# Stacks of query and key parts: copied from SBUF to SBUF, part by part, in place of a copy in DRAM

## The chip, the cores and the metric

The kernel runs on the 8 cores of one Trainium2 chip. The metric is the time in microseconds of the slowest core. There is no communication between the cores.

## The reference

One post-norm transformer layer on `x` of shape (4, 2048, 256), 16 heads of 16 features. Attention is block-local with windows of 128 tokens, plus scores between 64 global tokens (every 32nd); positions outside the window are not masked, they have a score of 0 and take part in the softmax. Then a gated feed-forward part with a token shift.

```python
q = (x @ wq.T + bq).reshape(B, S, H, D)      # the same for k, v
loc = einsum('bnihd,bnjhd->bnihj', qw, kw) * scale          # inside each window of 128
scores[:, n, :, :, n, :] = loc                              # everything else stays 0
scores[:, gi, :, gi] += einsum('bihd,bjhd->bihj', q[:, gi], k[:, gi]) * scale
out = softmax(scores) @ v @ wo.T + bo
x = layernorm(x + out)
xr = mu_r * x + (1 - mu_r) * x_prev;  xk = mu_k * x + (1 - mu_k) * x_prev
x = layernorm(x + sigmoid(xr @ W_r.T) * (relu(xk @ W_k.T)**2 @ W_v.T))
```

## The kernel before, in words

Each core has half a sequence of one batch: 1024 tokens, which are 8 windows (w) of 128 and 4 chunks (c) of 2 windows.

**Units and parts.** A unit U = 2c + kind is the projection of one chunk, for queries (kind 0) or keys (kind 1). To keep float32 exactness with bf16 matmuls, each projection is cut into three bf16 parts: `first_part` (L891, ScalarE, semaphore `part1`), `rest_of` (L1108, VectorE), `second_part` (L901, ScalarE, `part2`), `third_part` (L1125 on VectorE or L1475 on GpSimd, `parts_done[kind]`). All three stand in the tile `parts`, four units deep, [128 partitions, 3, 512] bf16: 1 KB in a partition for each part. The 128 partitions are 16 features of a head by 8 heads.

**Stacks.** The scores need a layout with the features of a head on the partitions and the heads in the free dimension: a stack of 96 partitions, six blocks ("rows" in the code) of 16 partitions with 8 KB in each. Queries have their parts in the order 0,1,2,0,1,0 and keys in an order by which each row multiplies the right part, so one matmul of 96 contraction rows sums six products of parts. There are three stacks of each kind in use (`NSTACK`), so chunk 3 has the tiles of chunk 0. Partitions 96 and 97 carry the negative maxima (`load_maxima`, from `mT`) and ones.

**How a stack is filled.** `store_parts` (L362) waits for all three parts and copies them, 384 KB in 1 KB pieces, to `parts_dram`. `load_stack` (L368) waits until that copy has landed (`parts_out`), and for chunk 3 also for `t_mm`, and then issues three DMAs (L376), whose targets are 48, 32 and 16 partitions (384, 256, 128 KB), with 8 KB contiguous in each partition on both sides. One semaphore `stack_in[c]` counts all six DMAs of a chunk.

**Order.** Every engine has an order written out by hand. All DMAs but one are issued by SyncE (SP), strictly in the order of its program: initial loads; stores 0 and 1; `w_o`; stacks of units 0 and 1; two small stores of global maxima (L408), store 2, a wait for the small stores, the load of `cor` (L412); stack 2; store 3; `load_maxima(0)`; `x_tok`; small ones; stack 3 (L423); and so on; then for c = 2 and 3: stores 2c, 2c+1, `load_maxima(2c-2)`, stacks 2c and 2c+1, `load_maxima(2c-1)` (L433 to L439); at the end the output. `load_maxima(w)` waits for ScalarE's `maxima_copy(w)` (L951).

TensorE works in steps s = 0 to 8. In step s it does `scores(s, 0..3)` (L616, matmul L630; the first of each chunk, at s = 0, 2, 4, 6, waits for `stack_in`), the transposed scores of window s-1 (L634), `max_transposed(s)`, the values of window s-1, the transposes and output projection of window s-2, and the feed-forward matmuls (`gate` from step 5 on). ScalarE in step s begins with `gate_tanh(s-5)` (L977, L985), then `normal1(s-3)`, then the exponentials of window s-1 (L944) and the copies of what TensorE transposed. Before the first `gate_tanh` it waits for all of `parts_out` (L983), because `th`, its output, stands in the bytes of `parts`. In the same way `first_part` of units 4 to 7 waits for the store of the unit that had the slot before (L895).

Of the kernel before, what the change touches and what calls it, by code (L numbers as in the profile page):

```python
# [43 lines left out]
COR = NV + HEADS  # L44

RUNS = [[(0, 3), (0, 2), (0, 1)], [(0, 3), (1, 2), (2, 1)]]
SROWS = 6 * HEAD
MPART = 2
TROWS = SROWS + MPART  # L50
# [18 lines left out]
def slot(kind, part):  # L69

    return 2 - part if kind else part
# [8 lines left out]
def build(nc, xT, xoT, x_tok, x_row, xgT, wq, wk, wv, wo, wr, wk2, wv2, bqk, bv, bo, mu_rk, keep, out):  # L80
    f32, bf16, f32r = mybir.dt.float32, mybir.dt.bfloat16, mybir.dt.float32r
    ALU, ACT, AX = mybir.AluOpType, mybir.ActivationFunctionType, mybir.AxisListType

    parts_dram = nc.dram_tensor("parts_dram", (NCH, 2, 3, 128, KC * CT), bf16, kind="Internal").ap()
    cor_dram = nc.dram_tensor("cor_dram", (GOWN, COR), f32, kind="Internal").ap()
    vrest_dram = nc.dram_tensor("vrest_dram", (NW, NV), f32, kind="Internal").ap()
    out_win = out.rearrange("(w p) f -> w p f", p=WIN)
# [2 lines left out]
    with ctx:  # L90
# [6 lines left out]
        def sem(name):  # L97
            return ctx.enter_context(nc.semaphore(name))
# [177 lines left out]
        w_in = dict(q=wq_in, k=wk_in, v=wv_in)  # L276
        N_ROW, N_FFN = 3, 4

        parts_out = [sem(f"parts_out{p}") for p in range(NPARTS)]
        stack_in = [sem(f"stack_in{p}") for p in range(NCH)]  # L280
        neg_out, neg_in, cor_out, cor_in = sem("neg_out"), sem("neg_in"), sem("cor_out"), sem("cor_in")
        vr_out, vrest_in = sem("vr_out"), [sem(f"vrest_in{p}") for p in range(2)]
        m_in = sem("m_in")
# [60 lines left out]
        @block.sync  # L344
        def _(sp):
            sp.dma_start(W["q"][:, :, :], wq).then_inc(wq_in, 16)
            sp.dma_start(W["k"][:, :, :], wk).then_inc(wk_in, 16)
            sp.dma_start(b_col[:, :, :], bqk).then_inc(b_in, 16)
            sp.dma_start(x_sb[:, 1, :, :], xT[1]).then_inc(x_in[1], 16)
            sp.dma_start(xg_sb[:, :, :], xgT).then_inc(g_in, 16)  # L350
            sp.dma_start(W["v"][:, :, :], wv).then_inc(wv_in, 16)
            sp.dma_start(bv_row[:, :], bv.partition_broadcast(128)).then_inc(bv_in, 16)
            sp.dma_start(xo_sb, xoT).then_inc(xo_in, 16)
            for c in range(2, NCH):
                sp.dma_start(x_sb[:, c, :, :], xT[c]).then_inc(x_in[c], 16)

            sp.wait_ge(ones_done, 1)
            for p in range(NSTACK):
                sp.dma_start(stack[p][1][SROWS:TROWS, :, :],
                             ones[:, :].unsqueeze(1).broadcast_to([MPART, HEADS, CT])).then_inc(ones_in, 16)  # L360

            def store_parts(U):  # L362
                c, kind = divmod(U, 2)
                sp.wait_ge(parts_done[kind], c + 1)
                sp.dma_start(parts_dram[c, kind].rearrange("s p t -> p s t"), parts[:, U % NPARTS, :, :]
                             ).then_inc(parts_out[U % NPARTS], 16)

            def load_stack(U):  # L368
                c, kind = divmod(U, 2)

                sp.wait_ge(parts_out[U % NPARTS], 16 * (U // NPARTS + 1))
                if c >= NSTACK:
                    sp.wait_ge(t_mm, NG * CW * (c - NSTACK + 1))
                row = 0
                for s, n in RUNS[kind]:
                    sp.dma_start(stack[c % NSTACK][kind][HEAD * row:HEAD * (row + n), :, :].rearrange("p h t -> p (h t)"),  # L376
                                 parts_dram[c, kind, s:s + n].rearrange("s (d h) t -> (s d) (h t)", d=HEAD)
                                 ).then_inc(stack_in[c], 16)
                    row += n

            sp.dma_start(bo_row[:, :], bo.partition_broadcast(128)).then_inc(row_in, 16)
            sp.dma_start(h_x[:, :], x_row).then_inc(row_in, 16)
            sp.dma_start(keep_sb[:, :], keep).then_inc(row_in, 16)
            sp.dma_start(mu[:, :, :], mu_rk).then_inc(ffn_in, 16)
            def load_maxima(w):

                c, j = divmod(w, CW)
                sp.wait_ge(mT_sb, w + 1)
                for part in range(MPART):
                    sp.dma_start(stack[c % NSTACK][0][SROWS + part:SROWS + part + 1, :, WIN * j:WIN * (j + 1)],  # L390
                                 mT[HEADS * part:HEADS * (part + 1), w % 2, :]).then_inc(m_in, 16)

            def load_vrest(n):

                windows = (slice(0, CW), slice(CW, NW))[n]
                sp.dma_start(vrest[:, windows, :].rearrange("p w f -> p (w f)"),
                             vrest_dram[windows].rearrange("w f -> (w f)").partition_broadcast(128)
                             ).then_inc(vrest_in[n], 16)

            store_parts(0)  # L400
            store_parts(1)
            sp.dma_start(W["o"][:, :, :], wo).then_inc(wo_in, 16)
            load_stack(0)
            load_stack(1)

            sp.wait_ge(g_max, 1)
            for g in range(KC):
                sp.dma_start(cor_dram[:, NV + HB * g:NV + HB * (g + 1)], g_neg[GOWN * g:GOWN * (g + 1), :]).then_inc(neg_out, 16)  # L408
            store_parts(2)
            sp.wait_ge(neg_out, 16 * KC)  # L410
            sp.wait_ge(cor_zero, 1)
            sp.dma_start(cor[0:WIN:GAP, :, NV:COR], cor_dram[:, NV:COR].rearrange("(w r) f -> r w f", r=GPW)  # L412
                         ).then_inc(neg_in, 16)
            load_stack(2)
            store_parts(3)
            load_maxima(0)
            sp.dma_start(xt_sb[:, :, :], x_tok[:, 0:XW, :]).then_inc(xt_in[0], 16)

            sp.wait_ge(g_row, 1)
            sp.dma_start(cor_dram[:, 0:NV], g_out[:, :]).then_inc(cor_out, 16)  # L420
            sp.wait_ge(vr_done, 2)
            sp.dma_start(vrest_dram, vr_sb[:, :]).then_inc(vr_out, 16)
            load_stack(3)  # L423
            sp.wait_ge(cor_out, 16)
            sp.dma_start(cor[0:WIN:GAP, :, 0:NV], cor_dram[:, 0:NV].rearrange("(w r) f -> r w f", r=GPW)
                         ).then_inc(cor_in, 16)
            sp.wait_ge(vr_out, 16)
            load_vrest(0)
            load_maxima(1)
            load_vrest(1)  # L430
            for k in ("k2", "r", "v2"):
                sp.dma_start(W[k][:, :, :], W_DRAM[k]).then_inc(ffn_in, 16)
            for c in range(2, NCH):  # L433
                store_parts(2 * c)
                store_parts(2 * c + 1)
                load_maxima(2 * c - 2)
                load_stack(2 * c)
                load_stack(2 * c + 1)
                load_maxima(2 * c - 1)  # L439

            sp.wait_ge(x_bo_done, XW)
            sp.dma_start(xt_sb[:, :, :], x_tok[:, XW:NW, :]).then_inc(xt_in[1], 16)
            for w in range(2 * NCH - 2, NW):
                load_maxima(w)
            for w in range(NW):
                sp.wait_ge(o_done, w + 1)
                sp.dma_start(out_win[w], o_sb(w)).then_inc(y_out[w % NOUT], 16)
            for p in range(NOUT):
                sp.wait_ge(y_out[p], 16 * NW // NOUT)

        @block.tensor
        def _(pe):
# [163 lines left out]
            def scores(w, g):  # L616
                c, j = divmod(w, CW)
                if j == 0 and g == 0:
                    pe.wait_ge(stack_in[c], 16 * 2 * len(RUNS[0]))
                if w == 0 and g == 0:  # L620
                    pe.wait_ge(g_args, 1)

                upto(pe, smax_done, NG * w + g - 1)
                if g == 0:
                    upto(pe, mT_sb, w)
                q, k = stack[c % NSTACK]
                tok = slice(WIN * j, WIN * (j + 1))
                for i in range(GH):
                    h = GH * g + i
                    last = mm(S[:, g % 2, WIN * i:WIN * (i + 1)], q[0:SROWS, h, tok], k[0:SROWS, h, tok],  # L630
                              start=True, stop=True)
                last.then_inc(s_mm, 1)
# [244 lines left out]
        def _(act):  # L877
# [13 lines left out]
            def first_part(U):  # L891
                kind, p = U % 2, U % NPARTS
                act.wait_ge(qk_mm, U + 1)

                upto(act, parts_out[p], 16 * (U // NPARTS))  # L895
                for g in range(KC):
                    cols = slice(CT * g, CT * (g + 1))
                    fn(parts[:, p, slot(kind, 0), cols], proj_bank(U)[:, cols], ACT.Identity, bias=b_col[:, kind, g:g + 1]
                       ).then_inc(part1, 1)
# [77 lines left out]
            def gate_tanh(w):  # L977

                act.wait_ge(r_mm, w + 1)
                if w == 0:  # L980

                    for p in range(NPARTS):
                        act.wait_ge(parts_out[p], 16 * 2 * NCH // NPARTS)  # L983
                upto(act, v2_used, w - 1)
                fn(th[:, w % 2, :], r_bank(w)[:, 0:HID], ACT.Tanh, scale=0.5).then_inc(th_done, 1)  # L985

# [691 lines left out]
```

## Time and profile before

| | |
|---|---|
| median of 3 runs | 147.54 us (145.33 to 148.81) |
| span of the slowest core in the profiled execution (core 3) | 144.0 us |
| that execution's own time | not listed; the lowest run lies 1.3 us and the median 3.5 us above the span |
| spans of the 8 cores | 135.6 to 144.0 us |
| TensorE busy | 115.2 us, 80% of the span |
| VectorE, GpSimd, ScalarE busy | 97.7, 76.3, 65.1 us |
| DMA moved | 17.30 MB in 9521 packets |
| chain that ended last | DMA 37%, TensorE 25%, VectorE 15%, SP's queue 9% |

How to read it: the span runs from the first to the last instruction of one core. The chain that ended last is followed back from the last instruction, each time to what released it; a share of it is time in which only that thing was under way.

### The profile page before, as it was taken

The numbers are of one execution on the slowest core, as the hardware profiler recorded it, in microseconds if no ns is written. First come the engines' busy times: TensorE is split into PE (matmuls) and PEld (weight loads), VectorE is DVE, ScalarE is ACT, GpSimd is POOL, SyncE is SP. The second block draws the span as 40 slices with busy tenths as digits, with TensorE's granted clock in tenths as the row PEclk, the third lists the DMA queues.
The fourth block names the chain that finished last, engine by engine and source line by source line (L and its number), as shares of the span: only waits on it lengthen the run. The fifth ranks groups of instructions, "written<-read, shape, count | busy, mean of one in ns | idle before, by whom it ended". The sixth has DMA issues, their size and how long they took to land.

```text
span 144.0 us, 2917 instructions; the slowest of 8 cores (135.6 to 144.0 us)
## 1 busy us (share of the span) xinstructions
PE 115.2 (80%) x997; PEld 90.7 (63%) x997; DVE 97.7 (68%) x215; ACT 65.1 (45%) x158; POOL 76.3 (53%) x167
## 2 busy tenths in 40 slices
PE   6799787059998619999977999926999999898940
PEld 4599466046396418986946978715868775676820
DVE  6858999244748506825978997523688847877982
ACT  3368507101029303245871745810665859182460
POOL 7926492800302206823486585752197859875282
PEclk9999999755589955559998699996899999999998
DMA  4979969949308948935982038992000010101113
GB/s 146 194 186 328 255 178 178 196 108 189 123 8 140 206 109 278 291 120 121 187 170 78 0 110 152 187 163 92 5 5 0 6 38 0 43 0 36 39 36 109
DMA packets 9521, 17.30 MB, mean 120 GB/s; under 512 B 1913, under 2 KB 6562, under 8 KB 8738
## 3 DMA queue, kind: packets, MB, share of 16 engines
q1 hardware_dynamic: 9362, 16.85, 49.1%
q10 hardware_dynamic: 144, 0.26, 0.5%
q8 instruction: 8, 0.13, 0.4%
q14 instruction: 7, 0.06, 0.2%
HBM read 12.76 MB, written 4.24 MB: 118 GB/s over the span
## 4 chain that ended last, share of the span: by engine, by line
DMA 37%; PE 25%; DVE 15%; SPq 9%; issue 5%; ACT 4%; POOL 2%; POOLq 0%; DVEq 0%
DMA stack0k<-parts_dram 12%; DMA parts_dram<-parts 8%; DMA stack1k<-parts_dram 6%; DMA stack2k<-parts_dram 6%; PE S L630 5%; DMA w_v<-wv 5%; SPq L376 4%; PE A L457 3%; PE V L457 2%; DVE rest L1271 2%; PE B L738 2%; PE A L468 2%; PE C L457 2%; SPq L390 2%; PE T L647 1%
## 5 line engine op out<-in xcount | busy, mean ns | idle before, releaser
L1134 DVE TENSOR_REDUCE smax<-S 128x4 f32<-128x512 f32 x32 | 21.0, 686 | 23.4 <-PE S L630 23.2
L944 ACT ACTIVATE pT<-T 128x512 f32<-128x512 f32 x32 | 17.7, 590 | 3.9 <-PE T L647 3.9
L630 PE MATMUL S<-stack0k,stack0q 96*128 96x128 bf16 x64 | 6.9, 258 | 9.5 <-DMA stack0k<-parts_dram 9.5
L1584 POOL CAST m_parts<-negm 128x16 bf16<-128x16 f32 x8 | 1.6, 196 | 23.7 <-DVE negm L1357 23.5
L630 PEld LDWEIGHTS S<-stack0k,stack0q 96*128 96x128 bf16 x64 | 5.0, 115 | 11.2 <-DMA stack0k<-parts_dram 10.2
L659 PE MATMUL V<-pT,va_all 128*32 128x128 f32 x256 | 10.8, 282 | 0.0
L1513 POOL TENSOR_TENSOR ve<-mv,eps 128x1 f32<-128x1 f32 x16 | 3.7, 234 | 13.4 <-DVE mv L1313 11.5
L1523 POOL TENSOR_TENSOR rs<-ve,minus_half 128x1 f32<-128x1 f32 x16 | 9.2, 574 | 1.3
L457 PE MATMUL B<-w_o,attT 128*128 128x256 f32 x32 | 8.9, 400 | 0.3
L1058 ACT ACTIVATE av<-V 128x512 f32<-128x512 f32 x8 | 4.8, 598 | 9.1 <-PE V L659 9.1
L1569 POOL TENSOR_TENSOR x_bo<-xt_sb,bo_row 128x256 f32<-128x256 f32 x8 | 6.0, 747 | 5.4 <-DMA xt_sb<-x_tok 5.4
L659 PEld LDWEIGHTS V<-pT,va_all 128*32 128x32 f32 x256 | 6.4, 111 | 3.8 <-issue 2.7
L457 PE MATMUL A<-rest,w_k 128*128 128x256 f32 (+1 forms) x40 | 8.1, 345 | 0.7 <-DVE rest L1271 0.7
L1547 POOL TENSOR_TENSOR t_rest<-vrest,e_zero 128x272 f32<-128x272 f32 x8 | 5.6, 700 | 5.2 <-DMA vrest<-vrest_dram 5.2
L457 PEld LDWEIGHTS A<-rest,w_k 128*128 128x128 f32 x40 | 6.4, 190 | 2.0 <-DVE rest L1271 1.3
L630 PE MATMUL S<-stack1k,stack1q 96*128 96x128 bf16 x32 | 3.5, 266 | 4.5 <-DMA stack1k<-parts_dram 4.5
L647 PE MATMUL T<-stack0q,stack0k 98*128 98x128 bf16 x64 | 6.4, 243 | 0.8 <-ACT pT L944 0.7
L1553 POOL TENSOR_TENSOR other<-t_rest,t_cor 128x272 f32<-128x272 f32 x8 | 6.6, 830 | 0.6
L457 PEld LDWEIGHTS B<-w_o,attT 128*128 128x128 f32 x32 | 5.4, 189 | 2.5 <-issue 2.0
L457 PE MATMUL C<-w_r,xr 128*128 128x256 f32 x20 | 6.4, 451 | 0.1
L1307 DVE TENSOR_TENSOR y<-B,x_bo 128x256 f32<-128x256 f32 x8 | 3.3, 417 | 4.6 <-PE B L457 4.6
L972 ACT ACTIVATE rest<-A 128x512 f32<-128x512 f32 (+1 forms) x5 | 2.6, 512 | 8.2 <-PE A L457 8.2
(230 smaller groups left out, 339.0 us busy)
## 6 DMA issues: line engine op xcount, KB each, us to landing
parts_dram<-parts SPq DMA_DIRECT2D x8, 384.0 KB, 4.3
x1T<-xoT SPq DMA_DIRECT2D x1, 1024.0 KB, 10.6
xt_sb<-x_tok SPq DMA_DIRECT2D x2, 512.0 KB, 7.4
out<-parts SPq DMA_DIRECT2D x8, 128.0 KB, 1.7
vrest<-vrest_dram SPq DMA_DIRECT2D x1, 816.0 KB, 6.8
x_sb<-xT SPq DMA_DIRECT2D x3, 256.0 KB, 10.5
stack0q<-parts_dram SPq DMA_DIRECT2D x2, 384.0 KB, 5.6
stack0k<-parts_dram SPq DMA_DIRECT2D x2, 384.0 KB, 7.7
```

The lines of the kernel that those rows point to most:

```text
L376: sp.dma_start(stack[c % NSTACK][kind][HEAD * row:HEAD * (row + n), :, :].rearrange("p h t -> p (h t)"), parts_dram[c, kind, s:s + n].rear ...
L457: last = mm(dst, lhs(kc), rhs(kc), start=(kc == 0), stop=(kc == KC - 1))
L630: last = mm(S[:, g % 2, WIN * i:WIN * (i + 1)], q[0:SROWS, h, tok], k[0:SROWS, h, tok], start=True, stop=True)
L647: last = mm(T[:, g % 2, WIN * i:WIN * (i + 1)], k[0:TROWS, h, tok], q[0:TROWS, h, tok], start=True, stop=True)
L659: last = mm(V[32 * i:32 * (i + 1), WIN * g:WIN * (g + 1)], va_all[:, w, VW * h:VW * h + 32], pT[:, w % 2, h, :], start=True, stop=True)
L944: fn(pT[:, t % 2, GH * n:GH * (n + 1), :], T[:, n % 2, :].rearrange("p (h q) -> p h q", h=GH), ACT.Exp, scale=SCALE).then_inc(exp_done, 1)
L1058: fn(av[:, :], V[:, :], ACT.Copy).then_inc(av_sb, 1)
L1134: v.tensor_reduce(smax[:, w % 2, GH * n:GH * (n + 1)], S[:, n % 2, :].rearrange("p (h k) -> p h k", h=GH), AX.X, ALU.max, negate=True).the ...
L1523: scale = g_.tensor_tensor(rs[:, p, :], ve[:, p, :], minus_half[:, :], ALU.pow)
L1547: chain.link(g_.tensor_tensor(t_rest[:, :].rearrange(h3, h=HEADS), vrest[:, t, :].rearrange(h3, h=HEADS), ez, ALU.mult))
L1553: g_.tensor_tensor(other[:, p, :], t_rest[:, :], t_cor[:, :], ALU.add).then_inc(other_done, 1)
L1569: g_.tensor_tensor(x_bo[:, w % 2, :], xt_sb[:, w % XW, :], bo_row[:, :], ALU.add).then_inc(x_bo_done, 1)
```

## The change

`parts_dram`, `store_parts` and `parts_out` go. For each unit, six DMAs copy from `parts` in SBUF straight to the stack in SBUF, one for each block of 16 partitions: 128 source partitions with 1 KB each go to 16 partitions with 8 KB each. The DMAs of one part are issued when that part is ready: three blocks hold part 0, two part 1, one part 2. Each unit has a semaphore of its own (`stack_in[c][kind]`). What waited for the stores waits for the stacks: `first_part` of units 4 to 7, and the first `gate_tanh`. `w_o` is now loaded after the stacks of units 0 and 1, no longer before.

```diff
-RUNS = [[(0, 3), (0, 2), (0, 1)], [(0, 3), (1, 2), (2, 1)]]
+STACK_ROWS = [[(0, 3, 5), (1, 4), (2,)], [(2, 4, 5), (1, 3), (0,)]]
+NSLOT = sum(len(rows) for rows in STACK_ROWS[0])
...
-        parts_out = [sem(f"parts_out{p}") for p in range(NPARTS)]
-        stack_in = [sem(f"stack_in{p}") for p in range(NCH)]
+        stack_in = [[sem(f"stack_in{c}{k}") for k in "qk"] for c in range(NCH)]
...
-            def store_parts(U):
+            def load_part(U, part, ready):
+
                 c, kind = divmod(U, 2)
-                sp.wait_ge(parts_done[kind], c + 1)
-                sp.dma_start(parts_dram[c, kind].rearrange("s p t -> p s t"), parts[:, U % NPARTS, :, :]
-                             ).then_inc(parts_out[U % NPARTS], 16)
+                sp.wait_ge(*ready)
+                for row in STACK_ROWS[kind][part]:
+                    sp.dma_start(stack[c % NSTACK][kind][HEAD * row:HEAD * (row + 1), :, :].rearrange("p h t -> p (h t)"),
+                                 parts[:, U % NPARTS, slot(kind, part), :]).then_inc(stack_in[c][kind], 16)
 
             def load_stack(U):
                 c, kind = divmod(U, 2)
 
-                sp.wait_ge(parts_out[U % NPARTS], 16 * (U // NPARTS + 1))
                 if c >= NSTACK:
                     sp.wait_ge(t_mm, NG * CW * (c - NSTACK + 1))
-                row = 0
-                for s, n in RUNS[kind]:
-                    sp.dma_start(stack[c % NSTACK][kind][HEAD * row:HEAD * (row + n), :, :].rearrange("p h t -> p (h t)"),
-                                 parts_dram[c, kind, s:s + n].rearrange("s (d h) t -> (s d) (h t)", d=HEAD)
-                                 ).then_inc(stack_in[c], 16)
-                    row += n
+                load_part(U, 0, (part1, KC * (U + 1)))
+                load_part(U, 1, (part2, U + 1))
+                load_part(U, 2, (parts_done[kind], c + 1))
...
-            store_parts(0)
-            store_parts(1)
-            sp.dma_start(W["o"][:, :, :], wo).then_inc(wo_in, 16)
             load_stack(0)
             load_stack(1)
+            sp.dma_start(W["o"][:, :, :], wo).then_inc(wo_in, 16)
...
-            store_parts(2)
...
-            store_parts(3)
...
             for c in range(2, NCH):
-                store_parts(2 * c)
-                store_parts(2 * c + 1)
                 load_maxima(2 * c - 2)
...
-                    pe.wait_ge(stack_in[c], 16 * 2 * len(RUNS[0]))
+                    for kind in range(2):
+                        pe.wait_ge(stack_in[c][kind], 16 * NSLOT)
...
-                upto(act, parts_out[p], 16 * (U // NPARTS))
+                if U >= NPARTS:
+                    act.wait_ge(stack_in[(U - NPARTS) // 2][kind], 16 * NSLOT)
...
-                    for p in range(NPARTS):
-                        act.wait_ge(parts_out[p], 16 * 2 * NCH // NPARTS)
+                    for c in (NCH - 2, NCH - 1):
+                        for kind in range(2):
+                            act.wait_ge(stack_in[c][kind], 16 * NSLOT)
```

## Rows read from the trace of the kernel before

**Rows 1.** The page, busy time of each engine, share of the span and instructions.

```profile
PE 115.2 (80%) x997; PEld 90.7 (63%) x997; DVE 97.7 (68%) x215; ACT 65.1 (45%) x158; POOL 76.3 (53%) x167
```

**Rows 2.** The timeline of PE, the four first scores of a chunk: start, us, instruction, [idle before <-releaser].

```profile
30.24 1.03 PE L630 MATMUL S<-stack0k,stack0q 96*128 96x128 bf16 x8 [5.60 <-DMA stack0k<-parts_dram]
...
53.46 1.04 PE L630 MATMUL S<-stack1k,stack1q 96*128 96x128 bf16 x8 [4.45 <-DMA stack1k<-parts_dram]
...
76.60 0.62 PE L630 MATMUL S<-stack2k,stack2q 96*128 96x128 bf16 x8 [1.99 <-DMA stack2k<-parts_dram]
...
98.44 0.97 PE L630 MATMUL S<-stack0k,stack0q 96*128 96x128 bf16 x8 [3.92 <-DMA stack0k<-parts_dram]
```

**Rows 3.** The chain that ended last, chunks 0, 1 and 3: start, us, what.

```profile
21.74 8.46 DMA stack0k<-parts_dram
...
44.12 9.29 DMA stack1k<-parts_dram
...
89.03 9.36 DMA stack0k<-parts_dram
```

**Rows 4.** The same chain, the six issues of chunk 2.

```profile
64.91 0.56 SPq L376
...
65.51 0.42 SPq L376
65.98 0.42 SPq L376
...
66.44 0.42 SPq L376
66.90 0.42 SPq L376
67.36 9.19 DMA stack2k<-parts_dram
```

**Rows 5.** DMAs of those six issues: KB each, median us from issue to landing.

```profile
stack2q<-parts_dram SPq DMA_DIRECT2D x1, 384.0 KB, 5.2
stack2q<-parts_dram SPq DMA_DIRECT2D x1, 256.0 KB, 5.8
stack2q<-parts_dram SPq DMA_DIRECT2D x1, 128.0 KB, 6.4
...
stack2k<-parts_dram SPq DMA_DIRECT2D x1, 384.0 KB, 8.0
stack2k<-parts_dram SPq DMA_DIRECT2D x1, 256.0 KB, 8.7
...
stack2k<-parts_dram SPq DMA_DIRECT2D x1, 128.0 KB, 9.2
```

**Rows 6.** Windows of core 3; the last columns are PEclk, DMA share, GB/s.

```profile
16.00:18.00 2.00, 1.79 (x14) 1.49 (x12) 2.00 (x5) 1.08 (x2) 1.41 (x2) 1.00 0.98 306
...
67.20:76.00 8.80, 7.01 (x90) 5.55 (x89) 7.38 (x14) 6.08 (x15) 6.20 (x15) 1.00 0.97 194
...
94.50:98.40 3.90, 0.01 (x3) 0.00 (x0) 0.54 (x2) 0.60 (x1) 1.75 (x5) 1.00 0.96 189
```

**Rows 7.** The timeline of SP: issues ahead of the first and the last stacks.

```profile
11.85 0.35 SPq L384 DMA_DIRECT2D mu<-mu_rk  x1
...
83.36 0.38 SPq L365 DMA_DIRECT2D parts_dram<-parts  x1
83.79 1.13 SPq L390 DMA_DIRECT2D stack2q<-mT  x2
85.02 2.21 SPq L376 DMA_DIRECT2D stack0q<-parts_dram  x3
```

**Rows 8.** The timeline of DVE: the third parts of units 0 and 1.

```profile
12.08 1.47 DVE L1129 TENSOR_TENSOR parts<-rest,parts 128x512 bf16<-128x512 f32 x2
```

**Rows 9.** The timeline of ACT: `maxima_copy(4)` and the first `gate_tanh`.

```profile
82.09 0.27 ACT L951 ACTIVATE mT<-S 32x128 bf16<-32x128 bf16 x1 [0.43 <-PE S L755]
...
88.86 0.38 ACT L985 ACTIVATE parts<-C 128x256 f32<-128x256 f32 x1
```

More of the change, by code:

```diff
@@ L82, in build @@
     ALU, ACT, AX = mybir.AluOpType, mybir.ActivationFunctionType, mybir.AxisListType
-    parts_dram = nc.dram_tensor("parts_dram", (NCH, 2, 3, 128, KC * CT), bf16, kind="Internal").ap()
     cor_dram = nc.dram_tensor("cor_dram", (GOWN, COR), f32, kind="Internal").ap()
```

## The prediction

> **What bounds the kernel now.** I read the busy times first. TensorE is busy for 115.2 of 144.0 us and nothing else comes near [rows 1], so the 29 us in which it waits are what a transfer can give or take. Then the idle gaps of TensorE by releaser: the four first scores of a chunk stand behind a stack, for 5.60, 4.45, 1.99 and 3.92 us, 16.0 us together [rows 2]. The chain says the same from the other side: the last key stack of each chunk is on it [rows 3, 4]. So the stacks bound four places of the kernel, and between them TensorE works through a list in fixed order. A shift of one of these four starts moves all behind it, until a gap takes it up. Last I read what a stack transfer is limited by. In a stretch in which loads to all 128 partitions run, 306 GB/s pass at a DMA share of 0.98; while the stacks of chunk 2 are filled, the share is 0.97 and only 194 GB/s pass [rows 6]. The DMA engines are occupied but slow, so the targets, or how the bytes are spread, slow them, not the lack of work.
>
> **The price of a narrow copy.** The six DMAs of chunk 2 start at 64.91, 65.51, 65.98, 66.44, 66.90 and 67.36 [rows 4]; adding the time to landing [rows 5] they land at 70.1, 71.3, 72.4, 74.4, 75.6 and 76.5. In the queue each lands behind the one ahead, so the steps are their prices: 384 KB to 48 partitions 2.1 us (190 GB/s), 256 KB to 32 partitions 1.2 us twice (220 GB/s), 128 KB to 16 partitions 1.1 and 1.0 us (120 to 135 GB/s). The first, 5.2 us after its issue, has some 3.1 us that are not transfer: start and receipt. The pair of stacks thus is 3.1 + 8.5 = 11.6 us from its first issue. The narrow copy is the dearest per byte, and its step is too small rather than too large, since its first pieces start while the copy ahead still has engines at work.
>
> The change makes every copy a narrow one, 128 KB to 16 partitions, six for a unit. I call the price of one r. Below it is bounded by SP's issue, 0.42 us each [rows 4], and by the fastest rate seen, 128 KB at 306 GB/s = 0.43 us [rows 6]; the nearest row is the 16-partition copy of before, 1.0 to 1.1 us, and with the missing head start I take r = 1.2 us. Above, a copy that also reads SBUF, in pieces of 1 KB and not of 8, may be dearer; I allow 1.5 us.
>
> The Trainium skill (SBUF — State Buffer, Door 1: The DMA port swizzle) gives a mechanism for the slow narrow copies: the DMA side of SBUF has 16 ports, and four neighbouring partitions share one, so 16 neighbouring partitions reach 4 of the 16. By its figure of 435 GB/s for 16 ports, my estimate from that page is 109 GB/s for such a copy, or r = 1.2 us. Here the trace agrees in direction, 120 to 135 GB/s against 220 for twice as many partitions [rows 4, 5].
>
> **The change, place by place.** A pair of stacks now costs 3.1 + 12 x 1.2 = 17.5 us from its first issue (before: 11.6), a single one 6 x 1.2 = 7.2 us of transfer in place of 4.3.
>
> Chunk 0. The stores and their round trip go. SP is free at 12.2 [rows 7], part 0 of unit 0 is there, and the last part of unit 1 at 13.55 [rows 8], before SP gets to it. Landing at 12.2 + 17.5 = 29.7, and up to 1 us more for the initial loads still in the queue: 30.2, where it is now at 30.2 [rows 2, 3]. The gain of the round trip is eaten by the dearer copies: 0.
>
> Chunk 1. The query stack has slack (its issue stays behind the small stores). The key stack is issued in the same place after the same waits, and is what TensorE waits for [rows 2, 3]: + 2.9 us.
>
> Chunk 2. The stores are issued while SP waits for the maxima anyway, so their removal is worth nothing here; the loads start at 64.9 as before. 17.5 - 11.6 = + 5.9 us, with no cover, since TensorE waits already. Scores(4) starts at 76.6 + 8.8 = 85.4.
>
> Chunk 3. Before, the maxima of window 4 stood behind the store of unit 7: issued at 83.79 [rows 7], though the copy that they wait for ended at 82.36 [rows 9]. That is 1.4 us gained. The last part of unit 7 comes behind ten other copies now. First issue of the stacks at 82.36 + 1.2 + 8.8 = 92.4; the pair 17.5, and 0.9 for the delays that this pair has already (13.4 us from 85.02 to 98.39 where chunk 2 had 11.6 [rows 3, 7]). Landing at 110.8.
>
> The new wait. The first `gate_tanh` is at the head of ScalarE's step 5, at 88.86 [rows 9]. It waited for the stores, which had landed; now it waits for the stacks of chunk 3. Queued behind it on ScalarE are `normal1(2)`, all exponentials of window 4 and the copies of step 5. TensorE gets through scores(5) and two of four transposed scores, then stands; VectorE and GpSimd follow. So step 5, which until now ran beside the transfer, comes after it. From `gate_tanh` to the end of TensorE's step 5 at 94.5 it is 5.6 us [rows 6, 9]. Scores(6) starts at 110.8 + 5.6 = 116.4, before at 98.4 [rows 2]: + 18.0 us. The 3.9 us that TensorE idled before scores(6) [rows 6] are taken up in this number.
>
> At no cost: six more issues per chunk at 0.42 us (under the transfer, as r is larger); `w_o` behind the stacks (used some 20 us later); the waits of `first_part` for units 4 to 7 (stack 0 lands near 30 and ScalarE needs it past 41); 9.4 MB less DRAM traffic, which the rest of the queue uses only between the stacks. If SP stalled at the issues, only maxima behind them would be late, which queue behind the same copies anyway. From 98.4 on nothing touches a stack transfer, so the remaining 45.6 us move as a block. TensorE's clock falls in long waits; before it was at half speed in parts of these stretches too, and I leave the two against each other.
>
> Sum: 0 + 2.9 + 5.9 + (18.0 - 8.8) = 18 us. The span goes from 144.0 to 162. The median of the runs is 3.5 us above the span, so 165.5; I say 165. As a formula in r the sum is 42 r - 32.5: 9.5 us at 1.0, 18 at 1.2, 22 at 1.3, and nothing at 0.77.
>
> **Rivals.** *The copies are not slow* (the other side). What makes the stacks slow would be the reading of DRAM in 8 KB pieces, not the 16 partitions; SBUF to SBUF would run at SP's 0.42 us an issue. For it: no copy of before has SBUF on both sides and any size, so no row excludes it. Against it: 48, 32 and 16 partitions read the same DRAM layout, and have different rates. Then the wait at chunk 0 goes (-5.6), chunk 1 wins 4.3 - 2.5 = 1.8, chunk 2 its 2.0, and at chunk 3 the stacks land at 92.6 without the shifts: 3.7 us after `gate_tanh`, scores(6) at 98.2, -0.2. Together -9.6: 138 us. It decides at r under 0.77.
>
> The Trainium skill (DMA: Bandwidth & Descriptors, Why small descriptors are slow (HBM only)) says that transfers between SBUF and SBUF don't suffer from small descriptors as those with HBM do. That speaks for this rival; it would give the same 138 us if piece size were what decides.
>
> *The engines run ahead.* Neighbouring copies in SP's order go to blocks of different place; if an engine begins the next while the last is stalled, r is about 0.85, and the sum + 3: 151 us. For it: 256 KB to 32 partitions has 0.6 us per 16. Against it: there different engines have different targets from the start, while a 16-partition copy has all in one block.
>
> *Dearer copies.* Reading and writing SBUF at once: r = 1.5, + 30 us, 178 us. For it I have no row, against it none.
>
> *The new wait costs nothing*, as ScalarE's work is done by then: scores(6) at 110.8, + 12.4, 160 us. Against it: the exponentials of window 4 are behind it in program order.
>
> **Chances.** The forecast (r from 1.0 to 1.35 with the new wait): 0.62. Run ahead: 0.13. Not slow: 0.10. Dearer: 0.12. No new wait: 0.03. The range that leaves out some 2 in 10 is 152 to 175 us: r from 0.87 to 1.4. A measurement of this kernel tells about 2% (3 us). Faster by more: 0.10 (the first rival). Within: 0.05 (the run-ahead case at its fast end). Slower: 0.85.
>
> **What would show it.** The landing steps of the six copies of a unit: 1.2 us each, so 7.2 for a unit. A GB/s of some 110 at full DMA share while stacks are filled. Scores(0) near 30, scores(2) near 56, scores(4) near 85, scores(6) near 116. ScalarE idle ahead of the first `gate_tanh` for over 10 us with a stack as releaser, and TensorE idle ahead of `x1_transposed(2)` or the transposed scores, not ahead of scores(6). Wrong it is if copies land 0.8 us or less apart, or if ScalarE passes `gate_tanh` unheld.

## The result, and the profile after

The changed kernel takes 152.81 us (median of 5 runs, 151.17 to 154.25), the kernel before 147.54 us: a ratio of 1.045, 95% interval 1.038 to 1.052. It is slower, as forecast, but by 5.3 us and not by 18. Its profiled execution took 152.73 us with a span of 151.0. Some executions of every version show a lower clock on a die and run a few per cent longer; a ratio with an interval leaves them out, while medians and ratios of medians include them.

The forecast was worked out on core 3, so here is core 3 of the changed kernel (span 149.6 us): the first scores of chunks 0, 1 and 2, and what TensorE waits for in step 5, in the form of [rows 2].

```profile
28.13 1.01 PE L622 MATMUL S<-stack0k,stack0q 96*128 96x128 bf16 x8 [4.31 <-issue]
...
50.16 1.01 PE L622 MATMUL S<-stack1k,stack1q 96*128 96x128 bf16 x8 [3.30 <-issue]
...
76.37 1.01 PE L622 MATMUL S<-stack2k,stack2q 96*128 96x128 bf16 x8 [4.55 <-issue]
...
99.96 0.69 PE L720 MATMUL A<-ident,x_sb 128*128 128x128 f32 x2 [8.66 <-ACT x_sb L984]
...
105.72 0.62 PE L622 MATMUL S<-stack0k,stack0q 96*128 96x128 bf16 x8
```

The first three gaps are still those of the stacks. "issue" stands where the profile names no releaser; that it names none because TensorE now waits on two semaphores in turn is my reading. The fourth gap of [rows 2] has gone from its place: scores(6) starts with no idle time at all, and 8.66 us of idle time stand six microseconds earlier, released by ScalarE. ScalarE's timeline says what held it, to be read beside [rows 9]:

```profile
83.15 0.27 ACT L944 ACTIVATE mT<-S 32x128 bf16<-32x128 bf16 x1 [0.59 <-PE S L747]
...
99.03 0.39 ACT L979 ACTIVATE parts<-C 128x256 f32<-128x256 f32 x1 [9.15 <-DMA stack0k<-parts]
99.31 0.59 ACT L984 ACTIVATE x_sb<-y,shift,rs 128x256 f32<-128x256 f32 x1
```

The first `gate_tanh`, at 88.86 before, stands at 99.03 with 9.15 us of waiting for the key stack of chunk 3. The new wait bites as forecast.

SP's timeline, against [rows 7]:

```profile
11.26 3.83 SPq L366 DMA_DIRECT2D stack0q<-parts  x6
15.13 3.72 SPq L366 DMA_DIRECT2D stack0k<-parts  x6
...
41.47 3.75 SPq L366 DMA_DIRECT2D stack1k<-parts  x6
...
61.59 3.75 SPq L366 DMA_DIRECT2D stack2q<-parts  x6
65.38 3.71 SPq L366 DMA_DIRECT2D stack2k<-parts  x6
...
83.45 1.12 SPq L387 DMA_DIRECT2D stack2q<-mT  x2
84.68 4.30 SPq L366 DMA_DIRECT2D stack0q<-parts  x6
```

An issue of such a copy takes 3.75 / 6 = 0.62 us with the gap behind it, where one from DRAM took 0.46 with the gap and 0.42 without [rows 4]. The first and the last landing of the pair of chunk 2, on the same core (KB each, us from issue to landing):

```profile
stack2q<-parts SPq DMA_DIRECT2D x1, 128.0 KB, 3.3
...
stack2k<-parts SPq DMA_DIRECT2D x1, 128.0 KB, 7.8
```

The first lands at 61.6 + 3.3 = 64.9, the twelfth, issued near 68.5, at 76.3, and scores(4) starts at 76.37. Eleven steps in 11.4 us: 1.04 us for each copy of 128 KB to 16 neighbours, 126 GB/s. From the first issue to scores(4) it is 14.8 us (before: 11.7 [rows 2, 4]). The middle of the stretch in which the pair is filled, in the columns of [rows 6]:

```profile
64.00:76.00 12.00, 7.42 (x100) 5.78 (x98) 9.01 (x19) 6.18 (x16) 7.72 (x20) 1.00 1.01 113
```

A DMA share of 1.01 at 113 GB/s, where it was 0.97 at 194: the engines are fully occupied with 58% of the rate. (126 GB/s is the bytes of eleven copies over the time between landings, 113 is what the profile counts in this window.)

The places of the forecast, in us from the span's start:

| | scores(0) | scores(2) | scores(4) | gate_tanh(0) | scores(6) | end |
|---|---|---|---|---|---|---|
| core 3 before | 30.2 | 53.5 | 76.6 | 88.9 | 98.4 | 144.0 |
| core 3 after | 28.1 | 50.2 | 76.4 | 99.0 | 105.7 | 149.6 |
| forecast | 30.2 | 56.4 | 85.4 | 110.8 | 116.4 | 162 |
| median of 8 cores, before | 30.3 | 51.6 | 74.1 | 86.9 | 94.6 | 138.5 |
| median of 8 cores, after | 27.9 | 49.4 | 75.3 | 98.3 | 105.4 | 149.3 |

The last two lines say something that the slowest core hides. In the profiled executions the median core became 10.8 us slower, the slowest 7.0; the 5.3 us are between the medians of all executions. Before, the cores lay between 135.6 and 144.0 us; after, between 147.1 and 151.0.

### The profile page after: what moved, and what is told of

Same layout as the page of the kernel before. It is cut to its first block, busy times and chain, and to the rows that moved or that the text cites. A ratio compares the mean times of both kernels' runs of the same rounds, so it can differ in the third digit from the quotient of the medians.

```text
span 151.0 us, 2936 instructions; the slowest of 8 cores (147.1 to 151.0 us)
## 1 busy us (share of the span) xinstructions
PE 117.7 (78%) x997; PEld 92.1 (61%) x997; DVE 98.0 (65%) x215; ACT 65.3 (43%) x158; POOL 76.1 (50%) x167
## 4 chain that ended last, share of the span: by engine, by line
PE 35%; DVE 22%; DMA 15%; issue 9%; SPq 9%; ACT 5%; POOL 2%; POOLq 0%; DVEq 0%; ACTq 0%
SPq L366 5%; DMA stack0k<-parts 4%; DMA stack0q<-mT 4%; DMA cor_dram<-g_out 4%; PE A L459 4%; PE T L639 3%; PE B L448 3%; PE S L622 3%; PE V L448 3%; DMA x_sb<-xT 3%; PE V L651 3%; PE C L459 3%; PE A L448 3%; DVE smax L1128 3%; PE C L448 2%
## 5 line engine op out<-in xcount | busy, mean ns | idle before, releaser
L651 PE MATMUL V<-pT,va_all 128*32 128x128 f32 x256 | 11.5, 295 | 0.0
L720 PE MATMUL A<-ident,x_sb 128*128 128x128 f32 x14 | 3.3, 325 | 9.1 <-ACT x_sb L984 9.0
L448 PE MATMUL B<-w_o,attT 128*128 128x256 f32 x32 | 9.5, 421 | 0.3
L1252 DVE SCALAR_TENSOR_TENSOR parts<-parts,C 128x256 f32<-128x256 f32 x4 | 1.7, 414 | 10.0 <-PE C L448 10.0
L622 PE MATMUL S<-stack0k,stack0q 96*128 96x128 bf16 x64 | 6.3, 242 | 2.3 <-issue 2.3
L448 PEld LDWEIGHTS B<-w_o,attT 128*128 128x128 f32 x32 | 5.9, 204 | 2.8 <-issue 2.3
L720 PEld LDWEIGHTS A<-ident,x_sb 128*128 128x128 f32 x14 | 1.6, 163 | 9.5 <-ACT x_sb L984 9.2
L622 PE MATMUL S<-stack2k,stack2q 96*128 96x128 bf16 x32 | 3.5, 264 | 4.9 <-issue 4.9
L639 PEld LDWEIGHTS T<-stack0q,stack0k 98*128 98x128 bf16 x64 | 4.6, 109 | 4.0 <-DMA stack0q<-mT 1.8
```

The costliest lines, as they stand in the source:

```text
L448: last = mm(dst, lhs(kc), rhs(kc), start=(kc == 0), stop=(kc == KC - 1))
L639: last = mm(T[:, g % 2, WIN * i:WIN * (i + 1)], k[0:TROWS, h, tok], q[0:TROWS, h, tok], start=True, stop=True)
L651: last = mm(V[32 * i:32 * (i + 1), WIN * g:WIN * (g + 1)], va_all[:, w, VW * h:VW * h + 32], pT[:, w % 2, h, :], start=True, stop=True)
L720: last = tr(x1T_bank(w)[:, 128 * kc:128 * (kc + 1)], x1[:, w, 128 * kc:128 * (kc + 1)], ident[:, :])
```

## The experiments

**Which part of it is the new wait?** Two theories. A: the wait for chunk 3 ahead of `gate_tanh` costs most of what is lost. B: the transfers are the loss, and the wait stands where TensorE would idle anyway. Two kernels, one without the wait and one with nothing but it.

The first keeps the direct copies. `th` (and `u` beside it) stands in the bytes of `parts` that belong to units 4 and 5, so the wait for chunk 2 is what these two need. (The output of windows 2 and 3 stands in the bytes of unit 6, but it is written behind scores(6), which waits for chunk 3.)

```diff
-                    for c in (NCH - 2, NCH - 1):
-                        for kind in range(2):
-                            act.wait_ge(stack_in[c][kind], 16 * NSLOT)
+                    for kind in range(2):
+                        act.wait_ge(stack_in[NCH - 2][kind], 16 * NSLOT)
```

> The changed kernel, but the first gate_tanh waits for the stacks of chunk 2 only, whose slots of parts hold the bytes that it writes. Theory A (the wait for chunk 3 costs most of what the change lost): step 5 runs beside the transfer again, ScalarE passes gate_tanh near 89 us, and TensorE waits ahead of scores(6) until the stacks land near 99; scores(6) comes about 6 us earlier than in the changed kernel, and the time is 146 to 148 us, that of the kernel before. Theory B (the transfer itself is the loss, the wait only stands where TensorE would idle anyway): 151 to 153 us, as the changed kernel.

Measured: 147.53 us, kernel before on the same chip 145.10, ratio 1.018 (1.007 to 1.029). On its slowest core ScalarE isn't held, and the idle time is back ahead of scores(6):

```profile
90.69 0.39 ACT L978 ACTIVATE parts<-C 128x256 f32<-128x256 f32 x1
```

```profile
100.47 1.01 PE L622 MATMUL S<-stack0k,stack0q 96*128 96x128 bf16 x8 [4.12 <-issue]
```

In the changed kernel scores(6) comes 6.7 us behind the end of the transfer; here step 5 runs beside the transfer, and scores(6) waits for its end. Against 1.045 for the changed kernel, the wait is worth 1.045 / 1.018 = 1.027, some 4 us, by the two intervals 2 to 6. A holds. The rest, 1.018, is what the transfers cost: 2.4 us over the kernel before between the medians, where A had expected the time of the kernel before.

The second kernel is the one before with the wait added.

```diff
                     for p in range(NPARTS):
                         act.wait_ge(parts_out[p], 16 * 2 * NCH // NPARTS)
+                    for c in (NCH - 2, NCH - 1):
+                        act.wait_ge(stack_in[c], 16 * 2 * len(RUNS[0]))
```

> The kernel before, with the copy in DRAM, but the first gate_tanh waits for the stacks of chunks 2 and 3 too. Theory A: ScalarE stands from 89 to 98 us on the slowest core, less on others, and scores(6) moves by 5 to 6 us: 152 to 153 us, as much as the whole change. Theory B: no more than 1 us over the kernel before.

Measured: 151.15 us, ratio 1.038 (1.029 to 1.048), 5.6 us on this chip. ScalarE's timeline on its slowest core:

```profile
97.85 0.38 ACT L987 ACTIVATE parts<-C 128x256 f32<-128x256 f32 x1 [9.74 <-DMA stack0k<-parts_dram]
```

The wait alone, with the transfers of before, slows the kernel almost as much as the whole change does. That is 1 us less than theory A had put, and far from the 1 us at most of B.

**Why is a copy slow: its target or its source?** Theory P: 16 neighbouring partitions as the target limit it. Theory S: SBUF as the source, or the 1 KB pieces. Each stack is filled in one kernel from DRAM but by six copies to 16 neighbours:

```diff
-RUNS = [[(0, 3), (0, 2), (0, 1)], [(0, 3), (1, 2), (2, 1)]]
+RUNS = [[(s, 1) for s in (0, 1, 2, 0, 1, 0)], [(s, 1) for s in (0, 1, 2, 1, 2, 2)]]
```

> The kernel before with each stack filled from DRAM by six copies of 16 neighbouring partitions in place of three of 48, 32 and 16. The same bytes, the same 8 KB pieces, only narrower targets and twelve issues for a pair. Theory P (16 neighbouring targets are what limits a narrow copy): the pair of chunk 2 takes 12 us or more of transfer in place of 8.7, at 105 to 130 GB/s, and the time is 3 x 3 + 2, about 10 us more: 155 to 160 us. Theory S (what costs in the changed kernel is SBUF as the source, or the 1 KB pieces): the pair stays at 9 us and the time within 2 us of before.

Measured: 153.03 us, ratio 1.054 (1.044 to 1.064). The chain has the last copy of chunk 2's pair, whose first issue is at 66.02:

```profile
66.02 0.58 SPq L376
...
71.56 8.39 DMA stack2k<-parts_dram
```

That is 13.9 us for the pair, against 11.7 before, and in the stretch 68 to 79 the rate is 135 GB/s at full share:

```profile
68.00:79.00 11.00, 7.45 (x100) 5.81 (x98) 9.05 (x19) 6.08 (x15) 6.82 (x17) 1.00 1.00 135
```

The source and the pieces of before, and the slowness of after. On the eight cores the pair takes 13.2 to 14.2 us from its first issue to scores(4). The time is 2 us under the expected range, and the rate a little over the expected 105 to 130 GB/s; in kind P is what is seen, and S falls.

In the other kernel the source and the pieces are those of the changed kernel, and the 16 targets lie six partitions apart. Both kinds of stack are permuted in the same way, so each product of scores is the same sum.

```diff
-                    sp.dma_start(stack[c % NSTACK][kind][HEAD * row:HEAD * (row + 1), :, :].rearrange("p h t -> p (h t)"),
+                    sp.dma_start(stack[c % NSTACK][kind][row:SROWS:6, :, :].rearrange("p h t -> p (h t)"),
```

> The changed kernel, but each copy goes to 16 partitions six apart (row, row + 6, ..., row + 90) in place of 16 neighbours, the same for queries and keys, so that the product is the same. Source, pieces, number of copies and waits are those of the changed kernel. Theory P: the copies are no longer limited by their targets but by SP's issues of 0.64 us: a pair in 8 us in place of 12.8, TensorE waits at scores(2) and scores(4) shrink by 1 to 4 us, gate_tanh is held for 5 us less, and the time is 140 to 145 us. Theory S: a pair stays at 12 to 13 us and the time at 151 to 154 us.

Measured: 139.51 us, ratio 0.961 (0.957 to 0.965), a little better than expected. The pair of chunk 3 in the chain of its slowest core:

```profile
76.52 0.58 SPq L366
...
82.80 1.19 SPq L366
84.04 2.33 DMA stack0k<-parts
```

9.9 us from the first issue to the landing. A copy lands 2.3 to 2.5 us after its issue (medians of the query and of the key stack), the last one 2.3: next to nothing queues any more, and twelve issues at 0.63 us with the gap are 7.5 of the 9.9 us. DMA share and rate while the pairs of chunks 2 and 3 are filled:

```profile
58.00:66.00 8.00, 7.59 (x94) 5.83 (x93) 5.72 (x15) 5.15 (x12) 3.51 (x12) 1.00 0.58 167
77.50:85.50 8.00, 5.57 (x58) 4.40 (x56) 6.25 (x14) 1.82 (x3) 4.17 (x12) 0.99 0.65 188
```

More bytes per second at 0.6 of the share than the changed kernel moves at full share. One slice changed this, with not one byte, copy or wait less.

A part of the gain comes back through TensorE's clock. On this core scores(4) starts behind 0.31 us of idle time, in the changed kernel's core 3 behind 4.55, and the eight matmuls differ:

```profile
67.76 0.61 PE L622 MATMUL S<-stack2k,stack2q 96*128 96x128 bf16 x8 [0.31 <-issue]
```

0.61 us against 1.01. The mean granted clock is 0.92 to 0.98 on the eight cores here and 0.86 to 0.89 in the changed kernel. So what the faster copies give and what the higher clock gives stand together in these some 12 us; no run separates them.

The fourth corner is spread targets from DRAM:

```diff
-RUNS = [[(0, 3), (0, 2), (0, 1)], [(0, 3), (1, 2), (2, 1)]]
+RUNS = [[(s, 1) for s in (0, 1, 2, 0, 1, 0)], [(s, 1) for s in (0, 1, 2, 1, 2, 2)]]
...
-                    sp.dma_start(stack[c % NSTACK][kind][HEAD * row:HEAD * (row + n), :, :].rearrange("p h t -> p (h t)"),
+                    sp.dma_start(stack[c % NSTACK][kind][row:SROWS:6, :, :].rearrange("p h t -> p (h t)"),
```

> The fourth corner: the copy in DRAM stays, six loads per stack, each to 16 partitions six apart. Theory P (neighbouring targets limit): the pair of chunk 2 takes under 9 us from its first issue where the loads to 16 neighbours took over 14, and the time is 138 to 143 us, below the kernel before, though the round trip through DRAM is kept. Theory S' (spreading helps only copies with SBUF or 1 KB pieces on the reading side): 150 us or more, as with neighbours from DRAM.

Measured: 139.14 us, ratio 0.969 (0.948 to 0.990). The pair of chunk 2 takes 10.2 to 10.8 us from its first issue to scores(4) on the eight cores: not under 9, as expected, but 3 us less than with neighbours. P again. The four corners, as ratios to the kernel before:

| six copies a stack | to 16 neighbours | to 16 partitions six apart |
|---|---|---|
| from DRAM | 1.054 | 0.969 |
| from SBUF, with the long wait | 1.045 | 0.961 |

The step from one column to the other is worth 8.5% of the kernel before, the step from one line to the other under 1%, less than the intervals allow to tell from nothing. In the lines, though, the gain of leaving out the round trip and the price of the wait cancel.

**Do the engines run ahead from one copy to the next?** A price of 1.04 us is less than the 1.2 that I took. In the changed kernel the order of the six copies in chunks 2 and 3 was set by hand, to 0, 2, 1, 3, 4, 5 in one kernel and to 0, 4, 1, 5, 2, 3 in the other; all six now wait for the third part, in both alike.

```diff
+ORDER = (0, 2, 1, 3, 4, 5)
...
+                if U >= 4:
+                    sp.wait_ge(part1, KC * (U + 1))
+                    sp.wait_ge(part2, U + 1)
+                    sp.wait_ge(parts_done[kind], c + 1)
+                    part_of = {row: part for part in range(3) for row in STACK_ROWS[kind][part]}
+                    for row in ORDER:
...
```

> The changed kernel, but the six copies of the units of chunks 2 and 3 are issued in the order of blocks 0, 2, 1, 3, 4, 5. Blocks 0 and 2, and 1 and 3, lie 32 partitions apart. 
> The same with the order 0, 4, 1, 5, 2, 3, in which no copy follows one to a block 32 partitions away, inside a unit and from unit to unit. Theory R: 14.7 us or less for a pair, and at least 1 us less than with the order 0, 2, 1, 3, 4, 5. Theory F: no difference between the two orders.

There is one execution of the first (154.39 us) and two of the second (151.10 and 155.96), too few for the time, so I read the transfer: from the first issue of chunk 2's pair to scores(4), on core 2, in the order 0, 2, 1, 3, 4, 5:

```profile
63.67 3.81 SPq L381 DMA_DIRECT2D stack2q<-parts  x6
```

```profile
78.67 1.01 PE L632 MATMUL S<-stack2k,stack2q 96*128 96x128 bf16 x8 [5.87 <-issue]
```

and in the order 0, 4, 1, 5, 2, 3:

```profile
57.72 3.81 SPq L381 DMA_DIRECT2D stack2q<-parts  x6
```

```profile
71.96 1.01 PE L632 MATMUL S<-stack2k,stack2q 96*128 96x128 bf16 x8 [4.52 <-issue]
```

15.0 and 14.2 us; the changed kernel's core 2 has 73.14 - 58.43 = 14.7. On all eight cores it is 14.9 to 15.0, 14.0 to 14.2 and 14.7 to 14.8, and nowhere do they overlap. So order counts, in the direction of R and against F, but by 0.8 us and not by the 1 us or more that I had set; the first order takes 15.0 where R asked for 15.6. That fits engines which run ahead a little into a copy with other targets. No run shows them doing so.

**Both cures, and the price of the wait once more.**

> Both cures together: targets six partitions apart, and the first gate_tanh waiting for chunk 2 alone. If the two costs add, it is faster than the spread kernel (139.5 us) by what ScalarE is still held there, 4.8 us on its slowest core: 135 to 137 us. If TensorE is the bound of step 5 by then, the wait has little left to give: 138 to 140 us.

Its edit is that of the spread kernel and that of the shorter wait. Measured: 134.43 us beside 145.21 for the kernel before, a ratio of medians of 0.926. It is 5.1 us below the spread kernel, which ran on another chip (the kernel before took 145.10 there). So the costs add.

> The kernel with targets six apart and the shorter wait once more, in more rounds, as its first runs gave no interval. If it is what it looked like: 133 to 136 us, a ratio of 0.92 to 0.94 to the kernel before. If the first runs flattered it: as the spread kernel with the long wait, 0.96.

134.08 us beside 145.22, a ratio of medians of 0.923. Neither set gave an interval, but the two agree and no run of either kernel overlaps: its slowest of both sets is 138.65 us, the fastest of the kernel before on these chips 142.42. This version beats both kernels.

> The changed kernel itself, on the same chip and beside the same runs of the kernel before as the next one. Theory A and B alike: a ratio of 1.04 to 1.05 to the kernel before.

> The changed kernel with the first gate_tanh waiting for chunk 2 alone, beside the changed kernel. Theory A (the wait for chunk 3 is most of the loss): 4 us or more under the changed kernel, within 2% of the kernel before. Theory B (it costs nothing of its own): within 1 us of the changed kernel.

The changed kernel: 153.98 us, a ratio of medians of 1.060, above the expected 1.04 to 1.05 and without an interval; its four executions lie between 150.40 and 155.18. With the shorter wait: 146.47 us, 1.017 (1.011 to 1.023), between 145.39 and 147.51. The two ranges don't overlap, so the wait costs time again. How much it costs, these few executions do not fix: 7.5 us between the medians, 5.0 between the fastest.

## Why the prediction was wrong in size

The direction and both mechanisms came out: narrow copies are dear, and the wait of `gate_tanh` puts step 5 behind the transfer. What failed is the size of two terms: the price of a pair of stacks (put at 17.5 us, 14.8 in chunk 2), and chunk 1, where the key stack was to cost 2.9 us more and scores(2) came 1.2 us earlier instead. The sum was over three times too large. The median of 152.81 us lies only 0.8 above the lower end of the forecast's range. By its own steps, on core 3:

| place | forecast | measured |
|---|---|---|
| chunk 0 | 0 | -2.1 |
| chunk 1 | +2.9 | -1.2 |
| chunk 2 | +5.9 | +3.1 |
| chunk 3 with the wait | +9.2 | +7.5 |
| behind scores(6) | 0 | -1.7 |
| sum | +18 | +5.6 |

**The price of a pair.** I put it at 3.1 + 12 x 1.2 = 17.5 us; it is 14.8. Two terms are off, and with one sign. r was 1.04, the row that I had (1.0 to 1.1) and not the 1.2 to which I raised it for a missing head start. The order experiment fits that the next copy has a head start here too. And the part that isn't transfer is 14.8 - 12 x 1.04 = 2.3 us, not 3.1. I had taken it from a copy of 384 KB into an idle queue, less the step that such a copy shows when others are ahead of it. The first direct copy lands 3.3 us after its issue, transfer included. (The 2.3 us are a remainder and not a start-up time: a whole copy to spread targets lands in 2.3.) Together that is 2.7 us in the pair of chunk 2. A pair stands in three of the four places, and was put too high in each, but not by the same amount: it took 28.13 - 11.26 = 16.9 us in chunk 0 and 99.03 - 84.68 = 14.4 in chunk 3, where I had 18.4.

**Chunk 0.** The start of the pair was 11.26 against my 12.2, 0.9 us earlier. The pair took 16.9 us, 1.1 less than the 17.5 and the half microsecond of queueing that I had assumed. So the change gave 2.1 us here and not 0. These 16.9 us are 2.1 more than the pair of chunk 2 took; that this is the queueing behind the initial loads is not shown.

**Chunk 1** is the step that missed in sign. From the key stack's first issue to scores(2) it was 10.2 us before (43.23 to 53.46 [rows 2]); it is 50.16 - 41.47 = 8.7 us now. I left the time that the transfer of before lost behind `x_tok` in place and added 7.2 - 4.3 to it. A single stack is 2.3 + 6 x 1.04 = 8.5 us, which is what is measured, with nothing for `x_tok`. `x_tok` itself lands 8.4 us after its issue before and 5.9 now. That this queueing went because the two transfers no longer compete is my reading; no run changed `x_tok` alone. And core 3 was the extreme: over the eight cores this stretch was 7.5 to 10.2 us before, median 8.5, and is 8.4 to 9.5 now, median 8.7. On the median core six narrow copies thus took the place of three wider ones almost for nothing.

**Chunk 3 and the wait.** `gate_tanh` was held until 99.0; between it and scores(6) are 6.7 us, where I had 5.6. The stretch runs at a lower clock. Step 5 and the remaining stretch on core 3, the kernel before first:

```profile
89.20:94.50 5.30, 5.23 (x68) 3.81 (x66) 3.30 (x9) 3.71 (x11) 2.88 (x7) 1.00 0.98 179
98.40:144.00 45.60, 38.02 (x316) 29.35 (x316) 33.30 (x82) 23.41 (x54) 28.96 (x67) 0.95 0.08 26
...
99.50:105.70 6.20, 5.74 (x53) 4.23 (x53) 0.84 (x2) 3.40 (x10) 0.00 (x0) 0.70 0.02 4
105.70:149.60 43.90, 36.39 (x320) 28.05 (x316) 33.77 (x84) 24.10 (x55) 30.73 (x72) 0.98 0.11 38
```

So a stretch at a lower clock that followed scores(6) before now stands ahead of it. Step 5 became dearer by 1.1 us and the rest cheaper by 1.7. A third place is easily missed, the time from scores(4) to the maxima of window 4, before and after:

```profile
76.60:82.40 5.80, 5.80 (x52) 5.51 (x52) 4.96 (x13) 2.85 (x8) 3.33 (x10) 0.71 0.01 3
...
76.37:83.40 7.03, 7.03 (x52) 6.63 (x52) 4.39 (x10) 2.43 (x8) 1.84 (x6) 0.55 0.00 0
```

TensorE is busy throughout and does the same 52 matmuls. Behind 1.99 us of idle time they took 5.8 us at a granted clock of 0.71, behind 4.55 us they take 7.0 at 0.55, which is 1.2 us more. The three together are + 0.6 us, so "I leave the two against each other" was good to that.

The pair here, 14.4 us against my 18.4, missed by more than the other two pairs. The 0.9 in it was a slip besides: the rows beside it, 13.4 against 11.6, give 1.8. In the changed kernel this pair has no delay over that of chunk 2, so neither number belongs there.

**No cost, rightly:** the `first_part` waits (ScalarE is not held by them), the later `w_o`. Six more issues came at 0.6 us each and not at 0.42; under a transfer of 1.04 us a copy this stayed hidden, in the spread kernel it is most of a pair's time.

**The rivals.** "The copies are not slow" (138 us) was put at 0.10, and falls: they are, by their target. "The engines run ahead" named 151 us and is close to the time, but not for its reason: it asked for r = 0.85, measured is 1.04, and the order is worth 0.8 us in a pair. My formula at r = 1.04 still gives 11.2 us, 5.6 too many: 3.1 of them stand in chunk 1, 0.9 in chunk 2, 0.2 in chunk 0 and 1.7 behind scores(6), and chunk 3 takes 0.3 back. "The new wait costs nothing" is refuted twice.

**What the whole is made of.** Six copies to neighbours in place of three wider ones: + 5.4% (1.054). The direct path in place of the round trip, with the short wait: 1.018 / 1.054, - 3.4%. The long wait: + 2.7%. Together 1.045, as it must be, since the factors are quotients of measured ratios; by the intervals each is good to about 1.5%. The intended gain is there, some 5 us, and was spent by the shape of the copies and by a wait that came with a shared buffer.

The Trainium skill (SBUF — State Buffer, Door 1: The DMA port swizzle) says that 16 neighbours reach 4 of 16 ports and that partitions such as 0 to 3 and 32 to 35 share one. The spread kernel agrees with the first: 167 and 188 GB/s where neighbours had 113. The order experiment agrees in sign with the second, by 0.8 us. By the page's figures such a copy is at most 109 GB/s, my estimate; measured are 126 GB/s from landing to landing in a row of twelve, and the measurement decides. Some overlap of neighbouring copies with other ports would explain it, which no run shows directly.

## What to carry to other kernels

Look at where a DMA into SBUF writes. Here a share near 1 at 113 GB/s, where other transfers of the same kernel reach 306, was the sign of crowded targets, and scattering them took one slice, since the order of the partitions is free in a contraction. Before a wait is moved to a later event, look at what is queued behind it on its engine, and ask for exactly those bytes that the data share. And when a price is used twelve times in four places, take it from the nearest row as it stands, and keep corrections for the range.

## What the runs showed of the hardware

An issue on SP of a copy with 128 partitions on one side and 16 on the other took 0.58 to 0.59 us, of the DRAM loads with 16 partitions 0.42 us. A copy of 128 KB from SBUF to SBUF landed 2.3 us after its issue when its targets were spread and 3.3 us when they were neighbours and nothing was ahead of it. Twelve copies in a row to neighbours took 14.0 to 15.0 us by their order alone. Pieces of 1 KB between SBUF and SBUF were little dearer than pieces of 8 KB from DRAM: 14.7 to 14.8 against 13.2 to 14.2 us for a pair to neighbours, over the eight cores.
